# A new order of the stages of a 64-tile transformer loop, with TensorE's array form as a part of the order

### Which function is being tuned?

```python
x = emb[tokens] + pos_encoding                                  # (64, 128, 192)
q, k, v = heads(x @ wq + bq), heads(x @ wk + bk), heads(x @ wv + bv)
attn = softmax(q @ k.T / sqrt(16)) @ v                          # 12 heads
h1 = layer_norm(x + attn @ wo + bo, gamma1, beta1)
h = layer_norm(h1 + relu(h1 @ w1 + b1) @ w2 + b2, gamma2, beta2) # 192 -> 768 -> 192
xn = layernorm(h)
Q, K = heads(xn @ Wq.T), heads(xn @ Wk.T)
A = softmax(Q @ K.T * betas)
h = h + (A @ K) @ Wq + (A.T @ Q) @ Wk                           # T1 + T2
probs = softmax(layernorm(h) @ router_w.T)                      # 8 experts, top 2
h = h + sum over the 2 chosen experts e of weight_e * (silu(xn2 @ w1[e].T) @ w2[e].T)
```

### Which lines change?

The order of the stages on all four engines is another one, with one more skew. Three stages (`qkv`, `ff1`, `qk2`) are split into a part that uses 128 rows and a part that uses 64 rows, which now stand apart. The last 64 channels of `yy` and `lg` are multiplied with weights padded with zeros to 128 rows. The last value matmuls of `o` are made twice, so that they fill four groups of 32 columns. The scores of a tile lie in four PSUM banks in place of three, without a semaphore between the first three matmuls and the others; of the two reductions for the maximum, the first in order of issue (`max1`) now takes four heads and the other eight. The map of the PSUM banks is new, and waits are moved, added or dropped to suit; the lists of ScalarE, VectorE and GpSimd, not shown here, are reordered in the same manner. `rank`, `lg` and the layer norms hold their work but partly have another skew. The expert tiles are as before.

```diff
-SKEW = 7
+SKEW = 8
 RING = 16
-BANDS = [(2, 1024), (0, 0), (1, 512), (4, 256), (5, 768), (3, 1280)]
...
-        flat = ps[:, :, :].rearrange("p b n -> p (b n)")
-        SA = flat[:, 0:1536]
-        SB = flat[:, 1536:3072]
+        SA = [ps[:, 6, :], ps[:, 7, :], ps[:, 2, 0:2 * P], ps[:, 3, 0:2 * P]]
+        SA_AB = ps[:, 6:8:1, :]
+        SA_CD = ps[:, 2:4:1, 0:2 * P]
+        SB = [ps[:, 6, :], ps[:, 7, :], ps[:, 3, 0:2 * P], ps[:, 4, 0:2 * P]]
+        SB_AB = ps[:, 6:8:1, :]
+        SB_CD = ps[:, 3:5:1, 0:2 * P]
         XT = ps[:, 0, 0:2 * P]
-        QA = ps[:, 0, 0:2 * P]
-        KB = ps[:, 2, 0:P + D]
-        PT0 = ps[:, 2, :]
-        PT1 = ps[:, 6, :]
-        PT2 = ps[:, 6, :]
-        OO = ps[:, 1, 0:2 * P]
-        YY = ps[:, 4, 0:D]
-        H1T = ps[:, 7, 0:2 * P]
-        FA = ps[:, 7, 0:3 * P]
-        FB = ps[:, 6, 0:3 * P]
-        ZZ = ps[:, 5, 0:D]
-        XNT = ps[:, 3, 0:2 * P]
-        QA2 = ps[:, 3, 0:2 * P]
+        QA = ps[:, 2, 0:2 * P]
+        KB = ps[:, 1, 0:P + D]
+        PT0 = ps[:, 3, :]
+        PT1 = ps[:, 4, :]
+        PT2 = ps[:, 5, :]
+        OO = ps[:, 4, 0:2 * P]
+        YY = ps[:, 3, 0:D]
+        H1T = ps[:, 0, 0:2 * P]
+        FA = ps[:, 5, 0:3 * P]
+        FB = ps[:, 0, 0:3 * P]
+        ZZ = ps[:, 0, 0:D]
+        XNT = ps[:, 1, 0:2 * P]
+        QA2 = ps[:, 4, 0:2 * P]
         KB2 = ps[:, 1, 0:P]
         TOK = ps[:, 5, 0:3 * P]
-        P2T0 = ps[:, 4, :]
-        P2T1 = ps[:, 6, :]
-        P2T2 = ps[:, 7, :]
-        AA = ps[:, 6, 0:NG * P]
+        P2T0 = ps[:, 7, :]
+        P2T1 = ps[:, 4, :]
+        P2T2 = ps[:, 3, :]
+        AA = ps[:, 2, 0:NG * P]
         UU = ps[:, 0, 0:D]
-        X2T = ps[:, 5, 0:2 * P]
+        X2T = ps[:, 0, 0:2 * P]
         LG = ps[:, 7, 0:E]
-        RANK = ps[:, 1, 0:E]
-        COUNT = ps[:, 1, E:2 * E]
+        RANK = ps[:, 2, 0:E]
+        COUNT = ps[:, 2, E:2 * E]
...
-            def qkv(t):
+            def qkv_full(t):
                 pe_.wait_ge(xT_ready, t + 1)
                 if t > 0:
-                    pe_.wait_ge(pT0_ready, t)
+                    pe_.wait_ge(v_ready, t)
                 if t > 4:
-                    pe_.wait_ge(h2_ready, t - 4)
+                    pe_.wait_ge(aT_ready, t - 4)
...
+            def qkv_rest(t):
+                lo, hi = xT_sb[:, 0:P], xT_sb[:, P:2 * P]
...
-            def band_scores(t, dst, q, mix, k_lo, k_hi, band_done):
-
-                for m, o in BANDS:
-                    r = 32 * (m % 4)
-                    if m == 3:
-                        pe_.wait_ge(band_done, t + 1)
-                    rows = slice(r, r + 32)
-                    mm = pe_.matmul(dst[:, o:o + RH * P], (q if m < 4 else mix)[rows, :],
+            def band_scores(banks, q, mix, k_lo, k_hi):
+                for m in range(PAIRS):
+                    rows = slice(32 * (m % 4), 32 * (m % 4) + 32)
+                    mm = pe_.matmul(banks[m % 4][:, m // 4 * RH * P:(m // 4 + 1) * RH * P], (q if m < 4 else mix)[rows, :],
                                     (k_lo if m < 4 else k_hi)[rows, :, :].rearrange("p h n -> p (h n)"),
                                     start=True, stop=True)
-                    if m == 2:
-                        mm.then_inc(band_done, 1)
                 return mm
 
             def s(t):
-                pe_.wait_ge(v_ready, t + 1)
+                pe_.wait_ge(kbd_lo_ready, t + 1)
                 if t > 0:
-                    pe_.wait_ge(oT_ready, t)
-                band_scores(t, SA, qT[:, 0, :], qT[:, 1, :], kbd_lo, kbd_hi, s_band).then_inc(s_ps, 1)
+                    pe_.wait_ge(pT0_ready, t)
+                band_scores(SA, qT[:, 0, :], qT[:, 1, :], kbd_lo, kbd_hi).then_inc(s_ps, 1)
...
+                for pairs in ((0, 1, 2, 3), (4, 5, 4, 5)):
                     for j in range(2):
-                        for m in pairs:
-                            r, c = 32 * (m % 4), m // 4 * P
+                        for n, m in enumerate(pairs):
+                            r, c = 32 * n, m // 4 * P
...
-                pe_.matmul(YY, oT[0:DT, P:2 * P], wo_sb[0:DT, D:2 * D], start=False, stop=True).then_inc(y_ps, 1)
+                pe_.matmul(YY, oT[:, P:2 * P], wo_sb[:, D:2 * D], start=False, stop=True).then_inc(y_ps, 1)
...
+            def ff1_rest(t):
+                h = FM // 2
...
+            def qk2_rest(t):
+                lo, hi = xnT_sb[:, 0:P], xnT_sb[:, P:2 * P]
+                o = 3 * P
...
-                pe_.matmul(LG, x2nT_sb[DT:P, P:2 * P], rw_sb[DT:P, E:2 * E], start=False, stop=True).then_inc(lg_ps, 1)
+                pe_.matmul(LG, x2nT_sb[:, P:2 * P], rw_sb[:, E:2 * E], start=False, stop=True).then_inc(lg_ps, 1)
...
                     pe_.wait_ge(late_in, 16 * len(LATE))
+                at(i, 0, xT)
+                at(i, 6, lg)
+                at(i, 4, qk2_rest)
                 at(i, 5, a)
-                at(i, 0, xT)
+                at(i, 4, s2)
+                at(i, 2, h1T)
+                at(i, 0, qkv_full)
+                at(i, 5, u)
+                at(i, 0, qkv_rest)
+                at(i, 1, pT0)
+                at(i, 2, ff1_full)
+                at(i, 1, pT1)
+                at(i, 2, ff1_rest)
+                at(i, 0, s)
+                at(i, 1, o)
+                at(i, 4, tok)
+                at(i, 2, ff2)
+                at(i, 1, yy)
+                at(i, 4, p2T1)
                 at(i, 6, rank)
-                at(i, 4, s2)
-                at(i, 1, pT1)
-                at(i, 1, pT0)
-                at(i, 5, u)
-                at(i, 1, pT2)
-                at(i, 2, h1T)
-                at(i, 0, qkv)
-                at(i, 4, tok)
-                at(i, 1, o)
-                at(i, 2, ff1)
-                at(i, 0, s)
-                at(i, 1, yy)
+                at(i, 3, xnT)
+                at(i, 4, p2T0)
+                at(i, 5, x2nT)
                 at(i, 4, p2T2)
-                at(i, 5, x2nT)
-                at(i, 4, p2T1)
-                at(i, 3, xnT)
-                at(i, 2, ff2)
-                at(i, 4, p2T0)
-                at(i, 5, lg)
-                at(i, 3, qk2)
+                at(i, 0, pT2)
+                at(i, 3, qk2_full)
...
+                    bank, n = (src[h // 4], h % 4) if part < 2 else (src[h // 2 - 2], h % 2)
...
-                return dve.tensor_reduce(dst[:, h0:h1], src[:, h0 * P:h1 * P].rearrange("p (h n) -> p h n", n=P), AX.X,
-                                         ALU.max, negate=True)
+                return dve.tensor_reduce(dst[:, h0:h1].rearrange("p (b h) -> p b h", b=2),
+                                         src.rearrange("p b (h n) -> p b h n", n=P), AX.X, ALU.max, negate=True)
 
             def max0(t):
-                maxima(nmax, SA, 0, 4).then_inc(nm0_ready, 1)
+                maxima(nmax, SA_AB, 0, 8).then_inc(nm0_ready, 1)
 
             def max1(t):
                 dve.wait_ge(s_ps, t + 1)
-                maxima(nmax, SA, 4, 12).then_inc(nm1_ready, 1)
+                maxima(nmax, SA_CD, 8, 12).then_inc(nm1_ready, 1)
...
-        "wo": np.concatenate([a["L0_tok_wo"][:P], np.concatenate([a["L0_tok_wo"][P:]] * 2)], 1),
+        "wo": np.concatenate([a["L0_tok_wo"][:P], over(np.zeros((DT, D), np.float32), a["L0_tok_wo"][P:])], 1),
...
-        "rw": np.concatenate([a["L0_ffn_router_w"].T[:P], np.concatenate([a["L0_ffn_router_w"].T[P:]] * 2)], 1),
+        "rw": np.concatenate([a["L0_ffn_router_w"].T[:P], over(a["L0_ffn_router_w"].T[P:], np.zeros((DT, E), np.float32))], 1),
```

More of the change, by code:

```diff
@@ L560, in body @@
                     at(i, 0, gather)
[L561 to L564, removed]
                 at(i, 0, embed)
+                at(i, 8, sc1)
                 at(i, 0, res)
                 at(i, 3, h1b)
-                at(i, 3, pow1)
[L569 to L575, removed]
+                at(i, 4, eps2)
+                at(i, 4, pow2)
+                at(i, 8, sc0)
+                at(i, 6, eps3)
+                at(i, 6, pow3)
+                at(i, 1, norm2)
+                at(i, 5, norq2)
+                at(i, 2, pow0)
+                at(i, 4, spr20)
+                at(i, 3, pow1)
+                at(i, 7, ids)
             pool.wait_ge(zeros_ready, 3)
@@ L614, in xT @@
                 pe_.wait_ge(x_ready, t + 1)
-                if t > 0:
-                    pe_.wait_ge(p0_ready, t)
+                if t > 2:
+                    pe_.wait_ge(z_ready, t - 2)
+                if t > 5:
+                    pe_.wait_ge(x2nT_ready, t - 5)
                 transposed_pair(XT, x).then_inc(xT_ps, 1)
-            def qkv(t):
+            def qkv_full(t):
                 pe_.wait_ge(xT_ready, t + 1)
                 if t > 0:
-                    pe_.wait_ge(pT0_ready, t)
+                    pe_.wait_ge(v_ready, t)
                 if t > 4:
-                    pe_.wait_ge(h2_ready, t - 4)
+                    pe_.wait_ge(aT_ready, t - 4)
                 lo, hi = xT_sb[:, 0:P], xT_sb[:, P:2 * P]
@@ L663, in pT0 @@
             def pT0(t):
```

(161 more changed lines are left out.)

20 lines of the change are left out of this document (3 added, 17 removed).

### What did one profiled run look like?

The page is one execution under the profiler, slowest core; times in us unless marked ns, Lnnn a source line. Parts: engine busy times, 40 slices in busy tenths (PEclk is TensorE's granted clock), DMA queues, the critical chain, the costliest instruction groups (busy, mean ns, idle before and its releaser), DMA issues.

```text
span 1862.0 us, 51545 instructions
## 1 busy us (share of the span) xinstructions
PE 1759.5 (94%) x17042; PEld 1501.7 (81%) x17042; DVE 1356.6 (73%) x4649; ACT 1111.0 (60%) x4626; POOL 978.1 (53%) x1313
## 2 busy tenths in 40 slices
PE   3899999999999999999999999999758999999997
PEld 2688888888888888888888888888657888888886
DVE  1588888888888888888888888887655555555564
ACT  1578778778778778777777777777512222222221
POOL 2345555555555555555554554554325555555555
PEclk9899999999999999999999999999879999999999
DMA  7000000000000000000000000000023334333333
GB/s 250 8 11 19 26 21 19 25 21 19 26 21 20 26 21 20 26 21 19 25 21 19 26 22 19 26 21 15 25 58 56 57 57 59 56 58 59 56 58 43
DMA packets 63808, 67.79 MB, mean 36 GB/s; under 512 B 9857, under 2 KB 59522, under 8 KB 63362
## 3 DMA queue, kind: packets, MB, share of 16 engines
q0 software_dynamic: 28800, 32.85, 10.8%
q1 hardware_dynamic: 34242, 32.05, 5.7%
q10 hardware_dynamic: 576, 0.41, 0.1%
HBM read 30.02 MB, written 35.27 MB: 35 GB/s over the span
## 4 chain that ended last, share of the span: by engine, by line
PE 69%; DMA 14%; POOL 5%; issue 4%; POOLq 4%; DVE 2%; ACT 1%; SPq 1%; DVEq 0%; ACTq 0%
DMA out<-prob,dest 13%; PE ps L660 10%; PE ps L645 10%; PE ps L721 7%; PE ps L706 5%; PE ps L686 3%; PE ps L785 3%; POOLq L584 3%; PE ps L710 3%; PE ps L771 3%; PE ps L776 2%; POOL out L595 2%; POOL ptick_sb L593 2%; PE ps L610 2%; PE ps L692 2%
## 5 line engine op out<-in xcount | busy, mean ns | idle before, releaser
L914 ACT ACTIVATE prob<-ps,nmax 128x128 f32<-128x128 f32 x1536 | 546.0, 406 | 19.8 <-DVE nmax L1109 19.8
L914 ACT ACTIVATION_READ_ACCUMULATOR prob<-ps,nmax 128x1 f32 x1536 | 379.1, 247 | 0.0
L1043 ACT ACTIVATE prob<-ps 128x512 f32<-128x512 f32 x136 | 81.3, 598 | 358.9 <-PE ps L862 358.9
L1109 DVE TENSOR_REDUCE nmax<-ps 128x8 f32<-128x1024 f32 (+1 forms) x256 | 242.4, 947 | 51.7 <-PE ps L645 51.6
L595 POOL DMA_INDIRECT out<-prob,dest x136 | 217.6, 1600 | 49.1 <-issue 46.4
L660 PE MATMUL ps<-id_sb,prob 128*128 128x128 f32 x1536 | 233.1, 283 | 9.5 <-DVE prob L1120 4.1
L660 PEld LDWEIGHTS ps<-id_sb,prob 128*128 128x128 f32 x1536 | 179.9, 144 | 49.6 <-issue 39.2
L496 POOL TENSOR_TENSOR sd<-mv,half_sb 128x1 f32<-128x1 f32 x64 | 35.3, 552 | 346.3 <-DVE mv L1175 346.3
L858 PE MATMUL ps<-prob,w_now 128*128 128x128 f32 x1088 | 152.6, 284 | 23.2 <-DVE w_now L1436 21.4
L858 PEld LDWEIGHTS ps<-prob,w_now 128*128 128x128 f32 x1088 | 136.5, 193 | 43.5 <-DVE w_now L1436 37.5
L1120 DVE TENSOR_TENSOR prob<-prob,rsum 128x1024 f32<-128x1024 f32 x128 | 158.9, 1242 | 4.2
(11 more groups left out here) (234 smaller groups left out, 4908.6 us busy)
## 6 DMA issues: line engine op xcount, KB each, us to landing
probT<-regions SPq DMA_DIRECT2D x136, 100.5 KB, 1.9
m_sb<-in_m SPq DMA_DIRECT2D x2, 3072.0 KB, 15.8
out<-h_ring SPq DMA_DIRECT2D x64, 96.0 KB, 1.6
out<-prob,dest POOLq DMA_INDIRECT x136
regions<-xs,slot POOLq DMA_INDIRECT x128
w_sb<-in_w SPq DMA_DIRECT2D x2, 576.0 KB
xg<-in_emb,idx_sb POOLq DMA_INDIRECT x64, 3.4
regions<-zero_rows SPq DMA_DIRECT2D x1, 804.0 KB, 5.0
```

Source lines behind the costliest of these rows:

```text
L914: e = act.activation(dst[:, h, :], src[:, h * P:(h + 1) * P], ACT.Exp, bias=nm[:, h:h + 1], accum_out=ls[:, h:h + 1])
L1109: return dve.tensor_reduce(dst[:, h0:h1], src[:, h0 * P:h1 * P].rearrange("p (h n) -> p h n", n=P), AX.X, ALU.max, negate=True)
```

### How long did it take before?

| what | value |
|---|---|
| time, median of 3 runs | 1861.0 us (1860.18 to 1864.68) |
| the profiled execution's own time | 1863.8 us |
| its span | 1862.0 us |
| granted TensorE clock, mean | 0.983 |
| PE busy | 1759.5 us (94%) |
| DVE busy | 1356.6 us (73%) |
| ACT busy | 1111.0 us (60%) |
| POOL busy | 978.1 us (53%) |

### What happened to the run time?

Faster: a run takes 3.8% less time than it did.

The changed kernel takes 1789.6 us (median of 4 runs, 1787.5 to 1797.7) against 1861.8 us: a ratio of 0.962, 95% interval 0.9595 to 0.9644. The profiled execution took 1790.0 us, its span is 1788.2 us.

A forecast was written before the change was run, and what follows sets the result against it. TensorE was taken to bound the tile loop, at 19.98 us a pass. From 1861 us, 102 less TensorE work, plus 19 of stalls and 8 for filling and draining, gave 1786, taken as 1784 us; range 1755 to 1830 us.

The forecast's parts named there:

- The main cause is the one named: TensorE bounds the loop over tiles; the change takes 1.6 us off its 19.98 us pass, 102 us in 64 passes.
- Fewer changes of the array's form: TensorE's pass: 16 changes between 128-row and 64-row matmuls become 10, at 0.15 to 0.19 us each, about 1.0 us less.
- Scores: TensorE's score stages: four matmuls side by side and no semaphore, 1.05 us for 1.38, twice a pass, 0.6 us less.
- the two other changes of form: TensorE's pass: those of the six saved changes of form not due to padding yy and lg, 0.15 to 0.19 us each.
- Stalls: Loop passes: with VectorE 90% and ScalarE 84% filled, stalls of some 0.3 us a pass, about 19 us.
- VectorE's fill: VectorE's 16.5 us of work would fill 90% of an 18.4 us pass, a ground for the stalls forecast.
- Ends: Filling and draining of the pipeline: one more skew lengthens them by about 8 us.
- The way to the other side: Both attentions' scores share banks 6 and 7; this ring could make passes 20.3 us, about 1890 us; slower had 0.05.

### Why the time came out as forecast, and where the sum did not

The forecast was 1784 us. Its sum, 1786 us, had 102 us less work on TensorE, 19 us of stalls and 8 us for a longer filling and draining of the pipeline. Measured were 1789.6 us, 72 us below 1861.8 us. The main cause is the one named: TensorE set the pass, and the change takes 1.82 us of work out of its 19.98 us. About half of that, 0.87 us, comes back as stalls, so a pass takes 19.03 us. The work that is left was laid bare by a variant whose other waits were removed (a third buffer for the rows that the router scatters, the gather of the next tile's rows issued earlier). There TensorE is busy 799.88 of 800 us, a pass takes 18.16 us, and the kernel 1746.1 us.

- **Fewer changes of the array's form.** I read 0.15 to 0.19 us for each and took six for 1.0 us. The padding of the last 64 rows of `yy` and `lg` to 128, put alone into the kernel before, is four changes less. It gave 33.5 us of time and 0.51 us a pass, not 0.68. The two at `yy` were worth 0.19 and 0.15 us, the two at `lg` only 0.09 and 0.10 us. The second 8-column matmul of `lg` stays at 0.22 us with 128 rows, against 0.12 us for its neighbour, so about half of the 0.19 us that I read there is not the form's. The Trainium skill, TensorEngine Tiling (Array Packing), section Key Properties, says that changing the tiling mode drains TensorE; the trace agrees that a change costs time, 0.15 to 0.19 us at `yy`.
- **Scores.** I forecast 1.05 us a stage for 1.38; measured were 1.06 and 1.09. The size was right and the reason only half. With a semaphore wait put behind four matmuls of the changed kernel's stage it took 1.44 us, behind three 1.42. So the saving hangs on having no wait, and the fourth matmul at a time gives nothing. In the trace of the kernel before, the wait held back one matmul of six: m = 3 started only when m = 2, which writes the same bank with different rows, was through, 0.2 us after its two neighbours, and its second half ran alone. The new banks let that wait go. The Trainium skill, TensorEngine Tiling (Array Packing), section PSUM Pressure, says that different row tiles cannot use one bank at the same time; no run here tried it.
- **What I left out of TensorE's sum.** Scores 0.61 us and padding 0.51 us leave 0.70 of 1.82 us, where I had some 0.3 us for the two other changes of form. By the starts of the stages, the 128-row parts of `qkv`, `ff1` and `qk2` together take 3.0 us where they took 3.6, and `u` and a group of transposes, which now stand between these parts and the 64-row ones, about 0.2 us more. The six matmuls of `ff2` take 1.95 us for 2.03, and `yy`'s first 0.33 for 0.52. How much of this is fewer changes of form and how much operands that are ready earlier was not tested.
- **Stalls.** I took 0.3 us a pass; they are 19.03 - 18.16 = 0.87 us, 56 us in 64 passes where I had 19. This is the step that failed. I gave the reason as VectorE's fill, but it is a ring through GpSimd and VectorE. The new order has GpSimd issue the gather of a tile directly ahead of the stage that needs it, so that it idles 2.4 us a pass, where in the kernel before it idled 0.5 us; this wait is on the ring that holds passes at 18.8 us. On top of it, 17 of 56 passes take 19.7 us: `x2n`, VectorE's write of the rows for the scatter, waits in every pass for a scatter to free one of two buffers, and in these passes it then runs into an operation of GpSimd and takes 1.1 to 1.3 us in place of 0.4 to 0.5. A third buffer took the long passes away (1776.6 us), and the gather moved to a better place the rest of the stalls (1746.1 us). The move also made an operation of GpSimd 1.0 us and `x2n` 0.36 us shorter, and their share was not separated. VectorE was 91% busy (724.48 us of 800) in that last kernel, with TensorE never idle, so fill alone was not the limit.
- **Ends.** I took 8 us more for one more skew. Beside 64 passes of 0.95 us less, the ends became about 12 us less. The trace has 1 us less ahead of the first start of `rank`, the router's matmul that runs once a pass, and 2 us less in the expert tiles. The six last passes, from the 58th start to the 64th, took 90.9 us before and take 73.1, 18 us less, where six passes in mid-loop differ by 6. Part of it is only where `rank` stands in a pass. TensorE has less to do in them, 74.58 us before and 53.86 after, at the same mean granted clock of 0.90:

```profile
1264.30:1355.20 90.90, 74.58 (x739) 62.44 (x737) 61.53 (x226) 51.47 (x219) 39.33 (x60) 0.90 0.07 23
```

```profile
1210.30:1283.40 73.10, 53.86 (x617) 46.87 (x615) 46.80 (x196) 39.98 (x164) 33.79 (x51) 0.90 0.08 24
```

Which cause has how much of the ends was not tried.

In all, TensorE's work fell by 116 us and not by 102, the stalls were 37 us larger than forecast and the ends 20 us smaller. The errors have opposite signs, and the total came within 6 us of the forecast by luck as much as by reason. The way to the other side that I named, the banks that both attentions' scores now share, did not bind: with the third buffer and the gather moved TensorE had no gap, with those banks shared all the same.

How much of the 72 us is the scores' depends on what else binds. With a semaphore wait put into the scores of the changed kernel it took 1809.8 us, 20 us more; in the variant without the ring such a wait cost 44.9 us. The ring hides more than half of what such a wait costs TensorE.

### What carries over to other kernels?

When a change takes work off the engine that sets the pass, price not only that work but also the next ring. List each engine's waits on transfers that it issued itself; here two of them bound next, and the new order had itself put one of them there. A semaphore between small matmuls cost more here than the number of them side by side, so try to give each row group its own bank, which lets the wait go, before adding matmuls side by side. Before moving an operation of GpSimd, look at which SBUF operations of VectorE it will stand beside.

### What was not expected of the hardware?

`x2n`, a VectorE operation on 128x192 float32 in SBUF, took 0.37 us in nearly every pass of the kernel before. In the changed kernel it took between 378 and 1251 ns; with a third buffer for the rows that it writes, 1096 ns; with the gather then moved between other operations, 744 ns (the fastest variant); and with the gather directly ahead of two more GpSimd operations, 2867 ns. Three of these in lines (min/median/max in ns): the changed kernel, the third buffer, and the last.

```profile
L1265 DVE TENSOR_SCALAR xs<-h_ring,mv,rt x31: 378/436/1251, 314.0 to 886.2; 128x192 f32<-128x192 f32 x31
```

```profile
L1265 DVE TENSOR_SCALAR xs<-h_ring,mv,rt x32: 1093/1096/1098, 311.1 to 893.2; 128x192 f32<-128x192 f32 x32
```

```profile
L1264 DVE TENSOR_SCALAR xs<-h_ring,mv,rt x31: 371/2867/2873, 302.2 to 899.6; 128x192 f32<-128x192 f32 x31
```

The Trainium skill, SBUF — State Buffer, section Who interferes with whom, says that VectorE in some of its modes and GpSimd hold a shared pair of ports for a whole instruction and that the other is blocked outright. The traces agree with the blocking, and go further: in the last of these the wait lasted over three instructions of GpSimd, not one, and the chain of waits ran through it in a kernel that was 63 us slower, by a reordering that took no work in or out.
